# The first product of a conditioned-attention kernel, summed chunk by chunk as half weights land

## The chip, the cores and the metric

The kernel runs on one core of one Trainium2 chip. Its metric is the device time in microseconds (us) of one execution; the median of several executions is compared. The engines are named as in the profile: PE (TensorE, matmul), PEld (its weight loads), DVE (VectorE), ACT (ScalarE), POOL (GpSimd), SP (SyncE, which here only issues DMAs).

## The reference

Two layers run over `x` (4 batches of 1024 tokens, 512 wide). The first is an attention with a second, constant score; the second is a gated expert layer over 16 experts. Cut to what matters here:

```python
Q2 = X2 @ Wq2 + bq2
K2 = X2 @ Wk2 + bk2
V  = concat(X1e, X2) @ Wv + bv
A2 = einsum('bqd,bkd->bqk', Q2, K2) / sqrt(512)
A  = softmax(A2) - alpha * softmax(A1)      # X1 is one row per batch: softmax(A1) is constant
x  = x + einsum('bqk,bkd->bqd', A, V)
# second layer: a gate sigmoid(xr @ w_recept), and per token one of 16 experts
#   (relu(xk @ w_key[e])**2) @ w_value[e]; x = x + gate * that
```

The kernel never forms Q2 and K2 apart: it multiplies the two weights first, M = Wq2 times Wk2 transposed (scaled), and then takes z = x M and the scores z x. The term with bq2 comes in as a column `u_col`.

## The kernel before

All engine programs are written out by hand, each in its own queue order, with semaphores between them. A matmul of this kernel is made of three (`mm3`, lines 1160 to 1162): every operand is split into a rounded part (`_hi`, written by ACT) and the rest (`_lo`, written by DVE), and hi x hi, hi x lo and lo x hi are summed in one PSUM bank. So everything that PE multiplies goes first through PE transposes, an ACT pass (line 460) and a DVE pass (line 654 for transposed tiles, line 671 for M).

The start of the kernel, which the change touches, runs thus:

- SP (lines 343 to 374) issues the loads in queue order: both halves of the columns of Wq2, then both halves of Wk2 (four loads of 512 KB, semaphores `ld_wqk[0..3]`), the second half of batch 0's tokens into `x_in` (1 MB, `ld_x`), the token ids, six small loads (`ld_small`), and the upper half of Wv (`wv1_raw`). It then waits for the first four token transposes (`tr_done`) before it loads the other token half into the same `x_in`, and behind that the lower half of Wv and w_recept.
- PE (from line 1164) transposes the weights in eight groups of four 128x128 transposes (`tr_bank(0..7)`, all eight PSUM banks): the four chunks of Wq2 first, then the four of Wk2. Then come the four groups of token transposes (`transpose_x`, line 1184), and then M in four tiles, each summed over all four chunks at once (12 matmuls) into `out_bank(t)`, which are banks 6 and 7 in turn. Ahead of the fourth tile stand four small transposes of the four condition rows (line 1202, into `misc_ps`). Then PE waits for `misc_ok` and multiplies the condition rows with the upper half of Wv (line 1210, eight passes over 512 columns), then counts tokens by expert (lines 1215 to 1218, after `tot_ok`), transposes the other token half, and starts on z (`z_tiles`, lines 1160 to 1162 with `xT` and `m`), from where the first batch runs.
- ACT writes the hi parts in the same order: eight weight groups, four token groups, four tiles of M.
- DVE writes the lo parts and, between them, small work: the eight weight groups, the four token groups (`x_split(0, 0)`), the first tile of M (`m_split(0)`), then `wk_bq` with `u_col` (four passes, line 678, after `ld_small`), two small ops on alpha, `m_split(1)`, four linked ops on the token ids (lines 687 to 690), `m_split(2)`, sixteen compares into `onehot` (line 694), the copy of the transposed condition rows (`condT`, line 697, which sets `misc_ok`), `m_split(3)`, and the sums over `onehot` that set `tot_ok` (lines 700 to 704).

The bodies that the diff touches follow.

Of the kernel before, what the change touches and what calls it, by code (L numbers as in the profile page):

```python
# [5 lines left out]
F32 = mybir.dt.float32  # L6
# [4 lines left out]
ALU = mybir.AluOpType  # L11
AX = mybir.AxisListType

P = 128
# [4 lines left out]
def build(nc, A):  # L19
    B, S, D = A["x"].shape  # L20
# [3 lines left out]
    DC = D // P  # L24
# [6 lines left out]
    SCALE = 1.0 / float(D) ** 0.5  # L31
# [2 lines left out]
    KU = UNITS // 2  # L34
    LATE = 2
    LAG = 7
    GW = D + 2
    PAD = 8
    assert (D, J, FC, CT, E) == (512, 8, 8, 2, 16)
# [12 lines left out]
    with ExitStack() as ctx:  # L52
# [8 lines left out]
        ident = sb("ident", [P, P], F32)  # L61
# [25 lines left out]
        with ExitStack() as room:  # L87
            sbs = alloc(room)
            wq_raw = sbs("wq_raw", [P, DC, D], F32)
            wk_raw = sbs("wk_raw", [P, DC, D], F32)  # L90
# [5 lines left out]
        with ExitStack() as room:  # L96
# [3 lines left out]
            m_hi = sba("m_hi", [P, DC, D], F32R)  # L100
            m_lo = sba("m_lo", [P, DC, D], F32R)
# [9 lines left out]
            with ExitStack() as inner:  # L111
                sbs = alloc(inner)
                cond4 = sbs("cond4", [B, D], F32)
# [5 lines left out]
            with ExitStack() as inner:  # L119
                sbs = alloc(inner)  # L120
                wqT_hi = sbs("wqT_hi", [P, DC, D], F32R)
                wqT_lo = sbs("wqT_lo", [P, DC, D], F32R)
                wkT_hi = sbs("wkT_hi", [P, DC, D], F32R)
                wkT_lo = sbs("wkT_lo", [P, DC, D], F32R)
# [46 lines left out]
        ps = ctx.enter_context(nc.psum_tensor("ps", [P, 8, 512], F32))  # L171
        score_ps = ps[:, 0:2, :].rearrange("p a n -> p (a n)")
        row_ps = ps[:, 4, :]
        misc_ps = ps[:, 2, :]
        counts_ps = ps[:, 3, 0:B * E]
        total_ps = ps[:, 3, B * E:B * E + E]

        def tr_bank(n):
            return ps[:, n if n < TR0 else (0, 1, 4, 5)[(n - TR0) % 4], :]

        def wr_bank(g):
            return ps[:, 4 + g % 2, :]
# [4 lines left out]
        def out_bank(n):  # L187
            return ps[:, 6 + n % 2, :]
# [8 lines left out]
        ld_wqk = [sem(f"ld_wqk{i}") for i in range(4)]  # L197
        ld_x, ld_wv2, ld_wv1 = (sem(n) for n in ("ld_x", "ld_wv2", "ld_wv1"))
        ld_tok, ld_small, ld_brow, ld_wr = (sem(n) for n in ("ld_tok", "ld_small", "ld_brow", "ld_wr"))
# [6 lines left out]
        misc_done, misc_ok, u_ok = sem("misc_done"), sem("misc_ok"), sem("u_ok")  # L206
# [4 lines left out]
        tr_done, tr_hi, tr_lo = sem("tr_done"), sem("tr_hi"), sem("tr_lo")  # L211
        p_blocks, p_act, p_dve, p_hi, p_lo = (sem(n) for n in ("p_blocks", "p_act", "p_dve", "p_hi", "p_lo"))
        p_act_half, p_dve_half = sem("p_act_half"), sem("p_dve_half")
        out_done, out_hi, out_free = sem("out_done"), sem("out_hi"), sem("out_free")
# [28 lines left out]
        TR0, OUT0, HI0 = 8, 5, 4  # L243

        def TR(b, k):
            return TR0 + 2 * DC * b + k
# [23 lines left out]
        def half(p):  # L270
            return 1 - p
# [4 lines left out]

        L = NT - LAG
        POOL_GATES = (L, L + 1, L + 2)
# [61 lines left out]
        def _(sp):  # L340
            x_in_flat = x_in[:].rearrange("p j d -> p (j d)")
            for i, sem_half in enumerate(ld_wqk):
                raw, name, h = (wq_raw, wk_raw)[i // 2], ("Wq2", "Wk2")[i // 2], i % 2 * (D // 2)
                sp.dma_start(raw[:, :, h:h + D // 2], A[name][:, h:h + D // 2].rearrange("(c p) e -> p c e", p=P)
                             ).then_inc(sem_half, 16)
            sp.dma_start(x_in_flat, x_v[0][:, half(0) * JH * D:(half(0) + 1) * JH * D]).then_inc(ld_x, 16)
# [111 lines left out]
        def _(act):  # L458
            def hi(out, in_, done, bias=0.0, scale=1.0, func=ACT.Copy):
                nc.scalar.activation(out, in_, func, bias=bias, scale=scale).then_inc(done, 1)  # L460

            def tr_split(n, out):
                act.wait_ge(tr_done, n + 1)
                hi(out, tr_bank(n), tr_hi)
# [2 lines left out]
            nc.scalar.activation(warm[:], ident[:, 0:1], ACT.Copy)  # L467

            for k in range(2 * DC):
                tr_split(k, (wqT_hi, wkT_hi)[k // DC][:, k % DC, :])  # L470

            def x_split(b, p):
                h = half(p)
# [4 lines left out]
            x_split(0, 0)  # L478
            for k in range(DC):
                act.wait_ge(out_done, k + 1)  # L480
                hi(m_hi[:, k, :], out_bank(k), out_hi, scale=SCALE)

            def z_split(b, k0):
                for c in range(DC):
# [158 lines left out]
        def _(dve):  # L643
            chain = [0]

            def link(op):
                chain[0] += 1
                op.then_inc(dve_chain, 1)
                dve.wait_ge(dve_chain, chain[0])

            tt, ts, stt = nc.vector.tensor_tensor, nc.vector.tensor_scalar, nc.vector.scalar_tensor_tensor

            def lo(out, in_, hi_part, done):
                tt(out, in_, hi_part.bitcast(F32), ALU.subtract).then_inc(done, 1)  # L654

            for k in range(2 * DC):
                dve.wait_ge(tr_hi, k + 1)
                lo((wqT_lo, wkT_lo)[k // DC][:, k % DC, :], tr_bank(k), (wqT_hi, wkT_hi)[k // DC][:, k % DC, :], tr_lo)

            def x_split(b, p):  # L660
                h = half(p)
                for c in range(DC):
                    dve.wait_ge(tr_hi, TR(b, DC * p + c) + 1)
                    lo(xT_lo[:, c, h * SH:(h + 1) * SH], tr_bank(TR0 + DC * p + c),
                       xT_hi[:, c, h * SH:(h + 1) * SH], tr_lo)

            x_split(0, 0)

            def m_split(k):
                dve.wait_ge(out_hi, k + 1)  # L670
                stt(m_lo[:, k, :], out_bank(k), SCALE, m_hi[:, k, :].bitcast(F32), ALU.mult, ALU.subtract
                    ).then_inc(out_free, 1)

            m_split(0)

            dve.wait_ge(ld_small, 16 * 6)
            for t in range(DC):
                op = stt(wk_bq[:, t, :], wk_raw[:, t, :], SCALE, bq_row[:], ALU.mult, ALU.mult,
                         accum_out=u_col[:, t:t + 1])
# [1 line left out]
            dve.wait_ge(consts_ok, 1)  # L681
            link(ts(rest[:], alpha[:], -1.0, 1.0, ALU.mult, ALU.add))
            ts(mean_w[:], mean_w[:], alpha[:], None, ALU.mult).then_inc(mean_ok, 1)
            m_split(1)

            dve.wait_ge(ld_tok, 16)
            link(ts(e_int[:], tok[:], E - 1, None, ALU.bitwise_and))
            link(ts(tok[:], e_int[:], float(HASH_PRIME % E), None, ALU.mult))
            link(ts(e_int[:], tok[:], E - 1, None, ALU.bitwise_and))
            link(nc.vector.tensor_copy(e_f[:], e_int[:]))  # L690
            m_split(2)
            oh = onehot[:].rearrange("p b j e -> p (b j) e")
            for e in range(E):
                op = ts(oh[:, :, e], e_f[:], float(e), None, ALU.is_equal)
            link(op)
            dve.wait_ge(misc_done, 1)
            nc.vector.tensor_copy(condT[:].rearrange("p c b -> p (c b)"), misc_ps[:, 0:DC * B]).then_inc(misc_ok, 1)
            m_split(3)

            link(nc.vector.tensor_reduce(tot[:], onehot[:].rearrange("p b j e -> p b e j"), AX.X, ALU.add))  # L700
            link(nc.vector.memset(earlier[:], 0.0))
# [456 lines left out]
        def _(pe):  # L1158
            def mm3(out, l_hi, l_lo, r_hi, r_lo, start, stop):
                nc.tensor.matmul(out, l_hi, r_hi, start=start, stop=False)  # L1160
                nc.tensor.matmul(out, l_hi, r_lo, start=False, stop=False)  # L1161
                return nc.tensor.matmul(out, l_lo, r_hi, start=False, stop=stop)  # L1162

            pe.wait_ge(consts_ok, 1)
            for k in range(2 * DC):
                if k % 2 == 0:
                    pe.wait_ge(ld_wqk[k // 2], 16)
                raw = (wq_raw, wk_raw)[k // DC]
                for c in range(DC):
                    op = nc.tensor.transpose(tr_bank(k)[:, c * P:(c + 1) * P],  # L1170
                                             raw[:, c, (k % DC) * P:(k % DC + 1) * P], ident[:])
                op.then_inc(tr_done, 1)

            def transpose_x(b, p, first):
                pe.wait_ge(ld_x, 16 * (2 * b + p + 1))
                for c in range(DC):
                    if c == 0 and p == 0 and not first:
                        pe.wait_ge(exp_done, b * J)
                        pe.wait_ge(g_out, J * b - LAG)
                        pe.wait_ge(g_t_lo, J * b - LAG)  # L1180

                    pe.wait_ge(tr_lo, (1, 2, 5, 6)[c] if first and p == 0 else TR(b, DC * p + c) - 3)
                    for t in range(JH):
                        op = nc.tensor.transpose(tr_bank(TR0 + DC * p + c)[:, t * P:(t + 1) * P],  # L1184
                                                 x_in[:, t, c * P:(c + 1) * P], ident[:])
                    op.then_inc(tr_done, 1)

            transpose_x(0, 0, True)

            pe.wait_ge(tr_lo, 2 * DC)  # L1190
            for t in range(DC):
                if t >= 2:
                    pe.wait_ge(out_free, t - 1)
                for c in range(DC):
                    op = mm3(out_bank(t), wqT_hi[:, c, t * P:(t + 1) * P], wqT_lo[:, c, t * P:(t + 1) * P],
                             wkT_hi[:, c, :], wkT_lo[:, c, :], c == 0, c == DC - 1)
                op.then_inc(out_done, 1)
                if t == DC - 2:

                    pe.wait_ge(ld_small, 16 * 6)  # L1200
                    for c in range(DC):
                        op = nc.tensor.transpose(misc_ps[:, c * B:(c + 1) * B], cond4[:, c * P:(c + 1) * P],
                                                 ident[0:B, 0:B])
                    op.then_inc(misc_done, 1)

            pe.wait_ge(misc_ok, 1)
            pe.wait_ge(out_free, 3)
# [1 line left out]
            for c in range(DC):  # L1209
                op = nc.tensor.matmul(out_bank(4)[0:B, :], condT[:, c, :], wv1_raw[:, c, :],  # L1210
                                      start=(c == 0), stop=(c == DC - 1))
            op.then_inc(out_done, 1)

            pe.wait_ge(tot_ok, 1)
            nc.tensor.matmul(counts_ps, upper[:], tot[:].rearrange("p b e -> p (b e)"), start=True, stop=False)
            nc.tensor.matmul(counts_ps, ones[:], earlier[:, 0:B, :].rearrange("p b e -> p (b e)"),
                             start=False, stop=True)
# [207 lines left out]
```

## Time and profile before

| what | value |
|---|---|
| median of 3 executions | 1074.32 us (1073.56 to 1075.23) |
| profiled execution, its own time | 1074.06 us |
| its span in the trace | 1072.3 us, 15618 instructions |
| PE busy | 1034.4 us (96%) |
| DVE / ACT / POOL busy | 773.6 (72%) / 510.9 (48%) / 519.0 (48%) us |
| mean granted TensorE clock | 0.994 |

The busy shares are means over stages that differ. The change lies in the first 32 us of the span, so the timelines of that stretch, engine by engine, are what is to be read. In a timeline row the first number is the start and the second the duration, both in us from the span's start; what stands in brackets is the idle time of the engine just before the row and what ended it. The durations of neighbouring matmuls and of neighbouring vector passes overlap, so a rate is read from starts, not from durations.

### The profile page before, as it was taken

Reading aid. Unit: us, or ns where it says so; the run is one execution under the profiler, and the core shown is the slowest. Engines: PE = TensorE matmul, PEld = TensorE weight load, DVE = VectorE, ACT = ScalarE, POOL = GpSimd, SP = SyncE. Lnnn points to the kernel's source line nnn. Section 1 sums busy time; section 2 is a strip of 40 time slices with the busy share of each in tenths; the row PEclk is TensorE's granted clock in tenths of the full one; section 3 lists DMA queues with packets and bytes.
Section 4 is the critical chain, followed back from the end, with each engine's and each line's share of the span. In section 5 each row is a group of like instructions: output and inputs, shape, how many; then the busy total and the mean of one; then the engine's idle time right before and its main releaser. Section 6 shows DMA issues by size and latency. Waiting matters only on the chain.

```text
span 1072.3 us, 15618 instructions
## 1 busy us (share of the span) xinstructions
PE 1034.4 (96%) x5370; PEld 879.0 (82%) x5370; DVE 773.6 (72%) x1052; ACT 510.9 (48%) x884; POOL 519.0 (48%) x422
## 2 busy tenths in 40 slices
PE   7998998999999999999999999699999999999997
PEld 6786887888887888887888887589999999999996
DVE  5558588368589458598458588678778887788874
ACT  3334444244335234435324345266566765667653
POOL 0070555364365373455382548644454554445544
PEclk9999999999999999999999999899999999999999
DMA  8500012300132400132300331479999999999983
GB/s 305 196 12 0 21 40 83 143 1 10 40 138 79 147 10 11 40 119 78 122 17 11 118 118 40 149 196 287 251 272 242 244 280 245 275 246 259 266 224 41
DMA packets 140265, 144.16 MB, mean 134 GB/s; under 512 B 71720, under 2 KB 106536, under 8 KB 138168
## 3 DMA queue, kind: packets, MB, share of 16 engines
q1 hardware_dynamic: 129816, 116.22, 36.2%
q0 software_dynamic: 10400, 27.31, 10.0%
q8 instruction: 28, 0.46, 0.2%
q14 instruction: 21, 0.17, 0.1%
HBM read 108.86 MB, written 34.65 MB: 134 GB/s over the span
## 4 chain that ended last, share of the span: by engine, by line
PE 74%; DVE 16%; issue 4%; POOL 2%; ACT 1%; DMA 1%; POOLq 0%; SPq 0%; DVEq 0%; ACTq 0%
PE ps L1160 24%; PE ps L1162 24%; PE ps L1161 24%; DVE ps L780 4%; DVE prob_t L831 2%; DVE neg_max L826 2%; DVE pT_lo L654 2%; DVE xr L802 2%; DVE xr L800 2%; DVE x L766 1%; ACT prob L529 1%; PE ps L1184 1%; DMA x_in<-in_x 1%; PE ps L1291 1%; DVE xrT_lo L654 1%
## 5 line engine op out<-in xcount | busy, mean ns | idle before, releaser
L654 DVE TENSOR_TENSOR wu_lo<-w_raw,wu_hi 128x1024 fp32r<-128x1024 f32 x128 | 188.8, 1502 | 26.9 <-ACT wu_hi L460 26.3
L1121 POOL TENSOR_TENSOR h_lo<-hsq,h_hi 128x512 fp32r<-128x512 f32 x64 | 98.4, 1538 | 171.1 <-DVE hsq L936 171.1
L1160 PE MATMUL ps<-xe_hi,wu_hi 128*128 128x256 f32 x512 | 144.9, 283 | 0.2 <-DVE xe_lo L884 0.2
L1162 PE MATMUL ps<-xe_hi,wu_lo 128*128 128x256 f32 x512 | 144.9, 283 | 0.0
L1161 PE MATMUL ps<-xe_lo,wu_hi 128*128 128x256 f32 x512 | 144.9, 283 | 0.0
L460 ACT ACTIVATE wu_hi<-w_raw 128x1024 fp32r<-128x1024 f32 x128 | 129.8, 1049 | 0.0
L529 ACT ACTIVATE prob<-ps,neg_max 128x1024 f32<-128x1024 f32 x32 | 35.7, 1117 | 195.1 <-DVE neg_max L826 195.1
L780 DVE COPY ps<-prob_t 32x256 f32<-32x256 f32 (+1 forms) x288 | 114.9, 399 | 5.0
L494 ACT ACTIVATE ps<-prob_t 32x256 f32<-32x256 f32 (+1 forms) x288 | 101.9, 354 | 28.8 <-DVE prob_t L831 25.4
L1160 PE MATMUL ps<-v_hi,pT_hi 128*128 128x512 f32 x256 | 102.7, 401 | 10.6 <-DVE pT_lo L654 10.6
L1160 PE MATMUL ps<-xT_hi,z_hi 128*128 128x512 f32 x256 | 102.3, 400 | 2.6 <-ACT prob L529 2.6
L1162 PE MATMUL ps<-v_hi,pT_lo 128*128 128x512 f32 x256 | 100.5, 393 | 0.0
L1160 PE MATMUL ps<-wu_hi,h_hi 128*128 128x512 f32 x256 | 99.9, 390 | 0.6 <-POOL h_lo L1121 0.6
L1161 PE MATMUL ps<-v_lo,pT_hi 128*128 128x512 f32 x256 | 100.3, 392 | 0.0
L1162 PE MATMUL ps<-xT_hi,z_lo 128*128 128x512 f32 x256 | 100.0, 390 | 0.0
L1161 PE MATMUL ps<-wu_lo,h_hi 128*128 128x512 f32 x256 | 99.8, 390 | 0.0
L1162 PE MATMUL ps<-wu_hi,h_lo 128*128 128x512 f32 x256 | 99.6, 389 | 0.0
L1161 PE MATMUL ps<-xT_lo,z_hi 128*128 128x512 f32 x256 | 99.6, 389 | 0.0
L1160 PEld LDWEIGHTS ps<-xe_hi,wu_hi 128*128 128x128 f32 x512 | 98.2, 192 | 1.2 <-issue 0.6
L1161 PEld LDWEIGHTS ps<-xe_lo,wu_hi 128*128 128x128 f32 x512 | 98.2, 192 | 0.6
L1162 PEld LDWEIGHTS ps<-xe_hi,wu_lo 128*128 128x128 f32 x512 | 98.2, 192 | 0.0
L609 ACT ACTIVATE relu<-ps 128x512 f32<-128x512 f32 x64 | 38.3, 599 | 121.1 <-PE ps L1162 121.1
(184 smaller groups left out, 2370.4 us busy)
## 6 DMA issues: line engine op xcount, KB each, us to landing
w_raw<-in_L_cond_w_key SPq DMA_DIRECT2D x64, 512.0 KB, 7.8
w_raw<-in_L_cond_w_value SPq DMA_DIRECT2D x64, 512.0 KB, 5.7
g_row<-gate_slots SPq DMA_DIRECT2D x16, 514.0 KB, 5.6
x_in<-in_x SPq DMA_DIRECT2D x8, 1024.0 KB, 5.7
x<-in_x SPq DMA_DIRECT2D x4, 2048.0 KB, 8.9
out<-x SPq DMA_DIRECT2D x4, 2048.0 KB, 9.0
xrow<-xk_slots SPq DMA_DIRECT2D x64, 128.0 KB, 6.1
wv_raw<-in_L_cond_Wv SPq DMA_DIRECT2D x2, 1024.0 KB, 11.3
```

Of the source, the lines that this page charges most:

```text
L460: nc.scalar.activation(out, in_, func, bias=bias, scale=scale).then_inc(done, 1)
L494: op = nc.scalar.activation(out, in_, ACT.Copy)
L529: nc.scalar.activation(prob[:], score_ps, ACT.Exp, bias=neg_max[:, i:i + 1], accum_out=row_sum[:, i:i + 1]).then_inc(exp_done, 1)
L609: nc.scalar.activation(relu[:, g % 2, :], ps[:, 2 + g, :], ACT.Relu).then_inc(relu_ok, 1)
L654: tt(out, in_, hi_part.bitcast(F32), ALU.subtract).then_inc(done, 1)
L780: op = nc.vector.tensor_copy(*block_move(j % 4, 2 + j // 4, g))
L800: tt(row, before, tile(b, j), ALU.subtract).then_inc(xr_sub, 1)
L802: tt(row, row, mr_row[:], ALU.mult).then_inc(xr_mul, 1)
L1121: tt(h_lo[:, 2 * g:2 * g + 2, :].rearrange("p f n -> p (f n)"), hsq[:, g % 2, :], h_hi[:, 2 * g:2 * g + 2, :].rearrange("p f n -> p (f n)" ...
L1160: nc.tensor.matmul(out, l_hi, r_hi, start=start, stop=False)
L1161: nc.tensor.matmul(out, l_hi, r_lo, start=False, stop=False)
L1162: return nc.tensor.matmul(out, l_lo, r_hi, start=False, stop=stop)
```

## The change

- SP loads the halves by turns: first half of Wq2, first half of Wk2, second half of Wq2, second half of Wk2.
- PE runs 12 transposes of the identity (`WARM`) into a bank that is not yet in use, as soon as the constants are there.
- PE transposes the weights chunk by chunk (Wq2 chunk, Wk2 chunk), in four PSUM banks in turn, and adds one chunk's products to all four tiles of M at a time (`m_part(c)`, four banks of their own), with the next transposes between: four groups of transposes, `m_part(0)`, two, `m_part(1)`, two, `m_part(2)`, the token transposes, `m_part(3)`. All four tiles of M are thus finished in `m_part(3)`.
- The transposes of the condition rows stand behind `m_part(3)` and wait for `m_split(0)`, whose bank they take.
- DVE runs `wk_bq`, the ops on alpha and the ops on the token ids ahead of `x_split(0, 0)`; `onehot` and the four `m_split` follow, and `condT` stands behind all four.

The diff, cut to its core:

```diff
+    WARM = 12
...
         def tr_bank(n):
-            return ps[:, n if n < TR0 else (0, 1, 4, 5)[(n - TR0) % 4], :]
+            return ps[:, (0, 1, 4, 5)[n % 4], :]
+
+        def m_bank(t):
+            return ps[:, (2, 3, 6, 7)[t], :]
...
             for i, sem_half in enumerate(ld_wqk):
-                raw, name, h = (wq_raw, wk_raw)[i // 2], ("Wq2", "Wk2")[i // 2], i % 2 * (D // 2)
+                raw, name, h = (wq_raw, wk_raw)[i % 2], ("Wq2", "Wk2")[i % 2], i // 2 * (D // 2)
...
             for k in range(2 * DC):
                 dve.wait_ge(tr_hi, k + 1)
-                lo((wqT_lo, wkT_lo)[k // DC][:, k % DC, :], tr_bank(k), (wqT_hi, wkT_hi)[k // DC][:, k % DC, :], tr_lo)
+                lo((wqT_lo, wkT_lo)[k % 2][:, k // 2, :], tr_bank(k), (wqT_hi, wkT_hi)[k % 2][:, k // 2, :], tr_lo)
...
-            x_split(0, 0)
-
             def m_split(k):
                 dve.wait_ge(out_hi, k + 1)
-                stt(m_lo[:, k, :], out_bank(k), SCALE, m_hi[:, k, :].bitcast(F32), ALU.mult, ALU.subtract
+                stt(m_lo[:, k, :], m_bank(k), SCALE, m_hi[:, k, :].bitcast(F32), ALU.mult, ALU.subtract
                     ).then_inc(out_free, 1)
-
-            m_split(0)
...
             ts(mean_w[:], mean_w[:], alpha[:], None, ALU.mult).then_inc(mean_ok, 1)
-            m_split(1)
...
             link(nc.vector.tensor_copy(e_f[:], e_int[:]))
-            m_split(2)
+            x_split(0, 0)
             oh = onehot[:].rearrange("p b j e -> p (b j) e")
             for e in range(E):
                 op = ts(oh[:, :, e], e_f[:], float(e), None, ALU.is_equal)
             link(op)
+            for t in range(DC):
+                m_split(t)
             dve.wait_ge(misc_done, 1)
             nc.vector.tensor_copy(condT[:].rearrange("p c b -> p (c b)"), misc_ps[:, 0:DC * B]).then_inc(misc_ok, 1)
-            m_split(3)
...
+            for k in range(WARM):
+                nc.tensor.transpose(m_bank(3)[:, 0:P], ident[:], ident[:])
+
+            def transpose_w(k):
+                c = k // 2
+                pe.wait_ge(ld_wqk[2 * (c // 2) + k % 2], 16)
+                if k >= 4:
+                    pe.wait_ge(tr_lo, k - 3)
+                raw = (wq_raw, wk_raw)[k % 2]
+                for t in range(DC):
+                    op = nc.tensor.transpose(tr_bank(k)[:, t * P:(t + 1) * P], raw[:, t, c * P:(c + 1) * P], ident[:])
                 op.then_inc(tr_done, 1)
+
+            def m_part(c):
+                pe.wait_ge(tr_lo, 2 * c + 2)
+                for t in range(DC):
+                    op = mm3(m_bank(t), wqT_hi[:, c, t * P:(t + 1) * P], wqT_lo[:, c, t * P:(t + 1) * P],
+                             wkT_hi[:, c, :], wkT_lo[:, c, :], c == 0, c == DC - 1)
+                    if c == DC - 1:
+                        op.then_inc(out_done, 1)
...
-                    pe.wait_ge(tr_lo, (1, 2, 5, 6)[c] if first and p == 0 else TR(b, DC * p + c) - 3)
+                    pe.wait_ge(tr_lo, TR(b, DC * p + c) - 3)
...
+            for k in range(4):
+                transpose_w(k)
+            m_part(0)
+            transpose_w(4)
+            transpose_w(5)
+            m_part(1)
+            transpose_w(6)
+            transpose_w(7)
+            m_part(2)
             transpose_x(0, 0, True)
...
+            m_part(3)
+
+            pe.wait_ge(out_free, 1)
+            pe.wait_ge(ld_small, 16 * 6)
+            for c in range(DC):
+                op = nc.tensor.transpose(misc_ps[:, c * B:(c + 1) * B], cond4[:, c * P:(c + 1) * P], ident[0:B, 0:B])
+            op.then_inc(misc_done, 1)
 
             pe.wait_ge(misc_ok, 1)
             pe.wait_ge(out_free, 3)
...
             pe.wait_ge(tot_ok, 1)
+            pe.wait_ge(out_free, 2)
```

ACT's loops over the weight groups and over M take the same new indices and banks.

## Rows read from the trace of the kernel before

**Rows 1.** Page, chain that ended last: shares of the span by engine.
```profile
PE 74%; DVE 16%; issue 4%; POOL 2%; ACT 1%; DMA 1%; POOLq 0%; SPq 0%; DVEq 0%; ACTq 0%
```
**Rows 2.** Timeline of SP, 0 to 35 us: issues of loads.
```profile
0.82 1.00 SPq L344 DMA_DIRECT2D wq_raw<-in_L_cond_Wq  x2
1.86 1.06 SPq L344 DMA_DIRECT2D wk_raw<-in_L_cond_Wk  x2
...
14.22 0.33 SPq L361 DMA_DIRECT2D x_in<-in_x  x1
```
**Rows 3.** Tiles wq_raw, wk_raw, x_in in turn, 0 to 60 us: load issue to landing.
```profile
DMA to landing us min/median/max: 4.3/4.8/5.3
...
DMA to landing us min/median/max: 6.3/6.7/7.2
...
DMA to landing us min/median/max: 5.0/8.0/9.2
```
**Rows 4.** Timeline of PE, 0 to 35 us.
```profile
5.25 3.57 PE L1170 MATMUL ps<-ident,wq_raw 128*128 128x128 f32 x16 [5.25 <-DMA wq_raw<-in_L_cond_Wq]
8.66 2.09 PE L1170 MATMUL ps<-ident,wk_raw 128*128 128x128 f32 x16
12.22 1.96 PE L1184 MATMUL ps<-ident,x_in 128*128 128x128 f32 x16 [1.48 <-DMA x_in<-in_x]
13.94 0.48 PE L1160 MATMUL ps<-wkT_hi,wqT_hi 128*128 128x512 f32 x1
...
16.80 0.39 PE L1160 MATMUL ps<-wkT_hi,wqT_hi 128*128 128x512 f32 x1
...
25.61 3.60 PE L1210 MATMUL ps<-wv_raw,condT 128*4 128x512 f32 x8
...
31.53 0.48 PE L1160 MATMUL ps<-xT_hi,m_hi 128*128 128x512 f32 x1
```
**Rows 5.** Timeline of ACT, 0 to 35 us.
```profile
2.73 0.20 ACT L467 ACTIVATE warm<-ident 128x1 f32<-128x1 f32 x1 [0.63 <-POOL mean_w L980]
6.38 0.60 ACT L460 ACTIVATE wqT_hi<-ps 128x512 fp32r<-128x512 f32 x1 [3.44 <-PE ps L1170]
```
**Rows 6.** Timeline of DVE, 0 to 35 us.
```profile
10.10 2.47 DVE L654 TENSOR_TENSOR wkT_lo<-ps,wkT_hi 128x512 fp32r<-128x512 f32 x4
...
18.24 0.68 DVE L678 SCALAR_TENSOR_TENSOR wk_bq<-wk_raw,bq_row 128x512 f32<-128x512 f32 x1
...
21.07 0.68 DVE L671 SCALAR_TENSOR_TENSOR m_lo<-ps,m_hi 128x512 fp32r<-128x512 f32 x1
21.67 0.17 DVE L687 TENSOR_SCALAR e_int<-tok 128x32 int32<-128x32 int32 x1
...
22.31 0.18 DVE L690 CAST e_f<-e_int 128x32 f32<-128x32 int32 x1
...
23.75 1.47 DVE L694 TENSOR_SCALAR onehot<-e_f 128x32 f32<-128x32 f32 x16
25.25 0.17 DVE L697 COPY condT<-ps 128x16 f32<-128x16 f32 x1
...
28.82 0.17 DVE L704 TENSOR_TENSOR earlier<-earlier,tot 128x16 f32<-128x16 f32 x1
```
**Rows 7.** Timeline of PE around two idle times, later in the span.
```profile
99.11 0.50 PE L1160 MATMUL ps<-xT_hi,z_hi 128*128 128x512 f32 x1 [2.56 <-ACT prob L529]
...
171.27 1.91 PE L1184 MATMUL ps<-ident,x_in 128*128 128x128 f32 x16
175.45 0.47 PE L1160 MATMUL ps<-v_hi,pT_hi 128*128 128x512 f32 x1 [2.28 <-DVE pT_lo L654]
...
176.08 0.63 PE L1162 MATMUL ps<-v_hi,pT_lo 128*128 128x512 f32 x1
...
179.40 0.40 PE L1161 MATMUL ps<-v_lo,pT_hi 128*128 128x512 f32 x1
```
**Rows 8.** Windows of 0.5 us: busy PE, PEld, DVE, ACT, POOL; PEclk; DMA; GB/s.
```profile
176.50:177.00 0.50, 0.50 (x3) 0.39 (x2) 0.47 (x3) 0.34 (x2) 0.50 (x1) 0.50 0.97 410
```

More of the change, by code:

```diff
@@ L469, in _ @@
             for k in range(2 * DC):
-                tr_split(k, (wqT_hi, wkT_hi)[k // DC][:, k % DC, :])
+                tr_split(k, (wqT_hi, wkT_hi)[k % 2][:, k // 2, :])
             def x_split(b, p):
@@ L480, in _ @@
                 act.wait_ge(out_done, k + 1)
-                hi(m_hi[:, k, :], out_bank(k), out_hi, scale=SCALE)
+                hi(m_hi[:, k, :], m_bank(k), out_hi, scale=SCALE)
             def z_split(b, k0):
@@ L1164, in _ @@
             pe.wait_ge(consts_ok, 1)
[L1165 to L1171, printed above, removed]
-                op.then_inc(tr_done, 1)
+            for k in range(WARM):
[8 more added lines that the diff above has]
+                    op = nc.tensor.transpose(tr_bank(k)[:, t * P:(t + 1) * P], raw[:, t, c * P:(c + 1) * P], ident[:])
+                op.then_inc(tr_done, 1)
+            def m_part(c):
[5 more added lines that the diff above has]
+                        op.then_inc(out_done, 1)
             def transpose_x(b, p, first):
@@ L1186, in transpose_x @@
                     op.then_inc(tr_done, 1)
-            transpose_x(0, 0, True)
[L1190 to L1204, printed above, removed]
+            for k in range(4):
[7 more added lines that the diff above has]
+            m_part(2)
+            transpose_x(0, 0, True)
+            m_part(3)
[4 more added lines that the diff above has]
+            op.then_inc(misc_done, 1)
             pe.wait_ge(misc_ok, 1)
```

## The prediction

> **What bounds the kernel now.** First the shares of the chain that ended last: PE 74%, DVE 16% [rows 1]. So the end is set by PE's queue order, and by DVE where PE waits for it. Next the timeline of PE over the first 32 us [rows 4], since all edits lie there: weight transposes from 5.25, token transposes at 12.22 behind their load, M from 13.94, the condition product at 25.61, first matmul of z at 31.53. From 12.22 on PE has no idle time of note. What follows 31.53 takes its data from this stretch, and the loads that it needs are landed or issued behind it; nothing there is tied to an absolute time. I therefore measure the change by one number: by how much the start at 31.53 moves. I expect that shift to reach the end undiminished. Last I read DVE's timeline of the same stretch [rows 6], because the change reorders DVE and lets PE wait for its last step.
>
> **Loads by turns.** The four halves are issued at 0.82, about 1.32, 1.86 and about 2.41 (two to a row) [rows 2] and land 4.3, 5.3, 6.3 and 7.2 us later [rows 3], so at 5.1, 6.6, 8.2 and 9.6. Sizes and order of the issues stay, so I take the same four times for Wq2 first, Wk2 first, Wq2 second, Wk2 second. The token half stays behind them (12.2). Cost: nothing.
>
> **Idle transposes.** The constants are there at 2.7, when ACT's first instruction starts [rows 5]. Sixteen transposes took 3.57 us at first and 2.09 us from 8.66 on [rows 4]: 0.22 and 0.13 each. Twelve at 0.22 take 2.6 us, to 5.4, about when the first half lands (5.1): up to 0.2 us in the way, no more. They end the slow stretch sooner: the weight transposes alone ended it after some 3 us before.
>
> **M chunk by chunk, on PE.** A warm group of four transposes takes 0.43 us (sixteen from 12.22 to 13.94), twelve matmuls 2.86 us (13.94 to 16.80) [rows 4]. From a group's end to ACT's start lie 0.25 us (5.25 plus 4 x 0.22, against 6.38), then ACT takes 0.60 [rows 5] and DVE 0.62 (2.47 for four) [rows 6]. The Wk2 group of chunk 0 runs from 6.65 to 7.1, its lo part is done at 8.6, and m_part(0) runs from 8.65 to 11.5. Two groups: 12.35. m_part(1): 15.2. Two groups: 16.1. m_part(2): 18.95; its own wait ended long before. Token transposes (1.72): 20.7. m_part(3): 23.5. Before, M ended just ahead of 25.61. So PE alone gains 2.1 us.
>
> **The same on DVE.** DVE cannot start its small work until the lo part of the last weight group. That group is transposed only behind m_part(1), ends at 16.1, and with 0.25, two ACT passes that queue up, and DVE's 0.62 its lo part lets DVE go on at 17.7. From there, in DVE's new order:
> - wk_bq, alpha and mean_w: 2.83 us (18.24 to 21.07), so 20.55;
> - four ops on the token ids: 0.85 (three steps from 21.67 to 22.31, and a fourth), so 21.4;
> - four token lo parts: 2.47, so 23.85 (their transposes are done at 20.7, ACT keeps ahead);
> - onehot: 1.50 (23.75 to 25.25), so 25.35;
> - four m_split at 0.60 (21.07 to 21.67): 2.40, so 27.75;
> - condT and the handoff to PE: 0.36 (25.25 to 25.61 in rows 4), so 28.1.
>
> All DVE prices are from [rows 6]. Before, three of the m_split and the small work lay beside M's matmuls; now all four m_split stand behind onehot, and condT behind them. PE is done with M at 23.5 and starts the condition product at 28.1 where it started at 25.61: **2.5 us later**, not 2.1 sooner. The rest of PE's way to z, 5.9 us, stays. The sums for `tot_ok` come behind condT: before they ended at 29.0, 3.7 us after condT's start with one m_split among them; the condition product ends 3.9 us after condT's start, so they stay covered, and lose the 0.1 by which PE waited for them. Net: +2.4 us.
>
> **Waits moved or added.** The transposes of the condition rows wait for m_split(0), done at 26.0, and take some 0.4 us; they are ready before condT asks. DVE's wait for the small loads comes at 17.7 instead of 18.24, where DVE showed no idle time [rows 6]: the loads were landed by 18.24, so this costs 0 to 0.55 us. I take 0, because SP's later loads no longer compete. Behind that wait stand the token lo parts and all m_split. SP's load of the other token half waits for the token transposes: issued at 20.7 instead of 14.22 [rows 2], and landing 5.0 to 9.2 us later [rows 3], by 29.9. PE wants it at about 32. Behind it on SP stand the loads of Wv's lower half and w_recept, used after z. Hidden, with 2 us of cover; without that cover it would cost what is late.
>
> **The clock.** PE now idles from 23.5 to 26.0 and, after some small transposes, from 26.4 to 28.1. The trace has an idle time of 2.56 us ahead of 99.11 after which matmuls stayed at the fast rate. But after sixteen transposes from 171.27 and then 2.28 us idle, the matmuls from 176.08 on took the slow rate, eight of them 3.32 us until 179.40 [rows 7], at a granted clock of 0.50, the 1.2 GHz level [rows 8]. Eight at the fast rate (2.86/12 each) are 1.9, so that fall cost 1.4 to 1.5 us. The new stretch of 4.6 us has far less in it than that of 171.27, so I hold the fall for likelier than not. Bounds: 0, and 5.2 us if both the condition product (3.5) and the token transposes (1.7) run at half speed throughout. I take 1.5, from the nearest row.
>
> **Sum.** 1074.06 (profiled execution, 0.26 below the median of 1074.32) + 2.4 + 1.5 = **1078.0 us**.
>
> **Rivals.**
> - *Chain without a fall of the clock.* The small transposes keep the clock up, or the idle time falls apart as at 99.11. 1074.06 + 2.4 = 1076.5.
> - *DVE keeps up (not slower).* One mechanism: DVE has done all its small work before M's last tile is there. Then the wait for condT follows M's end: 23.5 + 0.25 + 0.60 + 0.60 + 0.36 = 25.3, against 25.61: 0.3 us sooner, 1073.8. For it speaks that DVE was idle for 1 to 2 us at a time in this stretch; against it that its work behind the last weight group adds up to 10.4 us while PE needs 7.4 from there. It decides at a last weight lo part 2.5 us earlier than 17.7. It also shows how little is to be had: the 2.1 us gained on PE can't pass condT.
> - *The loads don't change places in time.* The first half of Wk2 lands no sooner than before (8.2): m_part(0), and all behind it, 1.5 us later. 1079.5. Against it: landings in issue order [rows 3].
> - *The idle transposes don't count.* Before, PE did only transposes from 5.25 on and went from 0.22 to 0.13 us each [rows 4], so they did end the slow stretch. If idle ones don't, Wk2's group ends 0.4 later and some 3 us of M run slow, 1.5 more: 1079.9. The Trainium skill ("TensorE: Matmul & The Clock Gate", Part 4: PE-mode transpose) says that transposes don't count as PE activity for the clock. The early rows speak against it, the fall after 171.27 for it.
>
> **How the numbers follow.** Forecast 0.55 (1077.2 to 1079.2, as the clock costs 0.8 to 2.8); chain without a fall 0.20; DVE keeps up 0.10; loads 0.08; idle transposes 0.07. The range runs from 1075.4 (between the covered chain and the bare one) to 1080.2. About 0.2%, 2.1 us, is what a measurement of this kernel can tell from no change, so slower begins at 1076.5. Slower: 0.52 of the forecast, half of the bare chain, 0.13 of the last two: 0.75. Same: the other half, 0.03, 0.02 and 0.05 of DVE keeping up: 0.20. Faster: 0.05.
>
> **What would show it.** Right: m_part(3) ends near 23.5, DVE without idle time from 17.7 to condT, condT's start near 27.7, the condition product at 28.1 with PE idle ahead of it, its passes at 0.86 instead of 0.43 us while the granted clock is 0.5, z at 34 or later. Wrong: condT that waits for m_split(3) on ACT rather than on DVE, or a second token half that holds PE behind the counts. The prediction also falls if a later stage takes the shift up.

## The result and the profile after

| | kernel before | changed kernel |
|---|---|---|
| median, seven executions each | 1074.74 us | 1078.15 us |
| lowest and highest | 1073.24 to 1076.18 | 1076.71 to 1079.41 |
| profiled execution, and its span | 1074.06, 1072.3 | 1077.06, 1075.3 |

The ratio is 1.0029, with a 95% interval from 1.0019 to 1.0039: slower by 3.4 us, where 1078.0 us and 3.7 us over the median of that time had been forecast.

The page of the changed kernel looks like that of before. First its part 1 (busy time, share and instructions of each engine), then the shares of the chain that ended last, next to [rows 1]:

```profile
PE 1040.2 (97%) x5382; PEld 882.3 (82%) x5382; DVE 771.9 (72%) x1052; ACT 511.1 (48%) x884; POOL 521.4 (48%) x422
...
PE 73%; DVE 17%; issue 4%; POOL 3%; ACT 2%; DMA 1%; POOLq 0%; DVEq 0%; ACTq 0%
```

PE counts 5.8 us more busy time. The twelve small transposes that were added make up 2.8 of it (first row below), so matmuls ran slower somewhere. The timeline of PE in the changed kernel shows where (start, duration, engine, line, and in brackets the idle time before, with what ended it):

```profile
2.76 2.82 PE L1168 MATMUL ps<-ident 128*128 128x128 f32 x12 [2.76 <-POOL mean_w L981]
5.37 1.06 PE L1177 MATMUL ps<-ident,wq_raw 128*128 128x128 f32 x4
6.28 0.69 PE L1177 MATMUL ps<-ident,wk_raw 128*128 128x128 f32 x4
6.80 0.60 PE L1177 MATMUL ps<-ident,wq_raw 128*128 128x128 f32 x4
...
8.44 0.50 PE L1161 MATMUL ps<-wkT_hi,wqT_hi 128*128 128x512 f32 x1 [0.60 <-DVE wkT_lo L659]
...
18.52 1.91 PE L1198 MATMUL ps<-ident,x_in 128*128 128x128 f32 x16
...
22.78 0.39 PE L1163 MATMUL ps<-wkT_hi,wqT_lo 128*128 128x512 f32 x1
25.71 0.41 PE L1217 MATMUL ps<-ident,cond 4*128 4x4 f32 x4 [2.55 <-DVE m_lo L674]
27.58 4.92 PE L1224 MATMUL ps<-wv_raw,condT 128*4 128x512 f32 x8 [1.46 <-DVE condT L699]
32.43 0.43 PE L1230 MATMUL ps<-tot,upper 128*128 128x64 f32 x2
...
34.82 0.48 PE L1161 MATMUL ps<-xT_hi,m_hi 128*128 128x512 f32 x1
```

Against [rows 4]: M's last matmul starts at 22.78, so M is done at 23.0, 2.5 us sooner than before. Then PE waits twice, 2.55 us for the first tile of m_lo and 1.46 us for condT, both from DVE. The condition product starts at 27.58 instead of 25.61. It then takes 4.85 us until the counts at 32.43; before it took some 3.5. z starts at 34.82 instead of 31.53, **3.3 us later**. DVE's timeline gives the reason for the waits:

```profile
16.78 0.68 DVE L659 TENSOR_TENSOR wkT_lo<-ps,wkT_hi 128x512 fp32r<-128x512 f32 x1
17.38 0.68 DVE L679 SCALAR_TENSOR_TENSOR wk_bq<-wk_raw,bq_row 128x512 f32<-128x512 f32 x1
...
21.07 2.48 DVE L659 TENSOR_TENSOR xT_lo<-ps,xT_hi 128x512 fp32r<-128x512 f32 x4
23.47 1.46 DVE L694 TENSOR_SCALAR onehot<-e_f 128x32 f32<-128x32 f32 x16
24.96 2.48 DVE L674 SCALAR_TENSOR_TENSOR m_lo<-ps,m_hi 128x512 fp32r<-128x512 f32 x4
27.37 0.16 DVE L699 COPY condT<-ps 128x16 f32<-128x16 f32 x1
```

None of these rows has an idle time in brackets: from the last weight group's lo part at 16.78 to condT at 27.37 DVE works without a break, and PE waits for its last step. And the windows of 0.5 us (PE, PEld, DVE, ACT and POOL busy, then the granted clock, the DMA share and GB/s) give the reason for the slow product:

```profile
26.00:26.50 0.50, 0.12 (x2) 0.03 (x1) 0.50 (x2) 0.00 (x0) 0.00 (x0) 1.00 1.04 401
26.50:27.00 0.50, 0.00 (x0) 0.00 (x0) 0.50 (x2) 0.00 (x0) 0.00 (x0) 0.87 1.02 369
...
28.00:28.50 0.50, 0.50 (x2) 0.11 (x1) 0.44 (x1) 0.00 (x0) 0.00 (x0) 0.50 0.95 340
...
30.50:31.00 0.50, 0.50 (x2) 0.09 (x1) 0.00 (x0) 0.00 (x0) 0.00 (x0) 1.00 0.27 102
```

The granted clock falls to 0.50 (1.2 GHz) in PE's idle time, shortly before 27, and is back at 1.00 by 30.5. The part of the product in between runs at half speed.

The shift is then carried through. Starts in the two traces of one matmul each, z, the first mean row (line 1274 before), the first matmul behind a 1.3 us wait at about 163, and the first expert matmul:

| | z | mean row | 163 | experts |
|---|---|---|---|---|
| before | 31.53 | 89.99 | 162.93 | 705.57 |
| changed | 34.82 | 93.27 | 166.21 | 708.55 |
| difference | 3.29 | 3.28 | 3.28 | 2.98 |

### The profile page after: what moved, and what is told of

It reads as the page before. It is cut to its first block, busy times and chain, and to the rows that moved or that the text cites. A ratio compares the mean times of both kernels' runs of the same rounds, so it can differ in the third digit from the quotient of the medians.

```text
span 1075.3 us, 15647 instructions
## 1 busy us (share of the span) xinstructions
PE 1040.2 (97%) x5382; PEld 882.3 (82%) x5382; DVE 771.9 (72%) x1052; ACT 511.1 (48%) x884; POOL 521.4 (48%) x422
## 3 DMA queue, kind: packets, MB, share of 16 engines
q0 software_dynamic: 10400, 27.31, 10.2%
## 4 chain that ended last, share of the span: by engine, by line
PE 73%; DVE 17%; issue 4%; POOL 3%; ACT 2%; DMA 1%; POOLq 0%; DVEq 0%; ACTq 0%
PE ps L1161 24%; PE ps L1163 23%; PE ps L1162 23%; DVE ps L781 4%; DVE prob_t L832 2%; DVE pT_lo L659 2%; DVE neg_max L827 2%; DVE xr L803 2%; DVE xr L801 1%; DVE x L767 1%; ACT prob L534 1%; PE ps L1198 1%; PE ps L1306 1%; DVE xrT_lo L659 1%; DMA gate_slots<-g_sb,scat_idx 1%
## 5 line engine op out<-in xcount | busy, mean ns | idle before, releaser
L499 ACT ACTIVATE ps<-prob_t 32x256 f32<-32x256 f32 (+1 forms) x288 | 101.9, 354 | 28.9 <-DVE prob_t L832 25.4
```

What stands on the lines that cost most here:

```text
L499: op = nc.scalar.activation(out, in_, ACT.Copy)
```

## The experiments

Theory: DVE's work behind the last weight group sets the start of the condition product, which costs 2 us, and the fall of the clock in the idle time that this opens costs 1.3 us more. Rivals: the product is slow for another reason; the wait on DVE hides another that is nearly as late; it is the place of M's parts, or DVE's order alone. In the diffs the changed kernel is the base unless another is named. Each ratio is against the kernel before, measured on the same chip.

### The clock: PE kept busy in its idle time

```diff
             m_part(3)
+            def keep_busy(n):
+                for k in range(n):
+                    nc.tensor.matmul(tr_bank(0), wqT_hi[:, 0, 0:P], wkT_hi[:, 0, :], start=True, stop=True)
+            pe.wait_ge(tr_lo, TR0 + 1)
+            keep_busy(10)
             pe.wait_ge(out_free, 1)
...
             op.then_inc(misc_done, 1)
+            keep_busy(5)
             pe.wait_ge(misc_ok, 1)
```

> The changed kernel, with PE kept busy in the two idle times ahead of the condition product: ten extra matmuls of 128x512 after M (from about 23.0, once bank 0 is free, to 25.3) and five after the transposes of the condition rows (26.1 to 27.3). Their results are not used; all that the reference needs is still computed. Theory (DVE's chain sets the start of the condition product, and the fall of the clock adds to it): the start stays at 27.6, the granted clock stays at 1.00 from 23 to 35, the product takes 3.5 us instead of 4.85, z starts 1.35 us sooner than in the changed kernel (about 33.5), and the time is about 2.0 us over the kernel before, a ratio of about 1.0018. Rival (the product is slow for another reason, such as the loads that run beside it): it still takes 4.85, ratio 1.003.

PE timeline of this kernel:

```profile
23.00 2.43 PE L1216 MATMUL ps<-wkT_hi,wqT_hi 128*128 128x512 f32 x10
...
27.60 3.60 PE L1231 MATMUL ps<-wv_raw,condT 128*4 128x512 f32 x8
...
33.52 0.48 PE L1161 MATMUL ps<-xT_hi,m_hi 128*128 128x512 f32 x1
```

One window of 0.5 us of it, in the product:

```profile
28.00:28.50 0.50, 0.50 (x3) 0.13 (x2) 0.46 (x1) 0.00 (x0) 0.00 (x0) 1.00 0.99 348
```

The start of the product has not moved (27.60), the clock stays at 1.00, the product takes 3.5 us again, and z comes 1.3 us sooner. The DMA traffic beside the product is the same (348 GB/s against 340), so it was not the loads. The ratio was 1.0001 (0.9993 to 1.0010), lower than expected. So the changed kernel and this one were run together on another chip:

> The changed kernel itself, unchanged, as the measure for the run beside it. Theory: the condition product starts at 27.6 with PE idle ahead of it, the clock falls in that idle time in this execution too, z starts at 34 to 35, ratio 1.002 to 1.004 against the kernel before. Rival (the fall seen in the first trace was chance): no fall, the product takes 3.5 us, z at 33.4, and the ratio is nearer to 1.002.

> The changed kernel with PE kept busy in its two idle times, once more, on the chip of the run beside it. If the fall of the clock costs what the two traces show, it is 1.3 us under the changed kernel, a ratio 0.0012 lower; if the first measurement (1.0001 against 1.0029) was right as it stands, 2.8 us, 0.0026 lower.

Measured: the changed kernel 1.0028 (1.0018 to 1.0037), this one 1.0016 (1.0007 to 1.0025). The difference of 0.0012, 1.3 us, is what the traces show, though the two intervals overlap; the first ratio of 1.0001 is not explained. In the second trace of the changed kernel the clock fell too, at about 27.5: the product ran from 27.82 to 32.87, and z started at 35.26.

### DVE's work: the tokens' ops in DVE's idle time

`token_work()` holds the ops on the token ids and the compares that are taken out further down.

```diff
             for k in range(2 * DC):
+                if k == 6:
+                    token_work()
                 dve.wait_ge(tr_hi, k + 1)
...
-            link(ts(e_int[:], tok[:], E - 1, None, ALU.bitwise_and))
...
-            for e in range(E):
-                op = ts(oh[:, :, e], e_f[:], float(e), None, ALU.is_equal)
-            link(op)
```

> The changed kernel, with the four ops on the token ids and the sixteen compares moved on DVE into the idle time between the sixth and the seventh weight group (13.9 to 16.2). All is computed. Theory (the sum of DVE's work behind the last weight group sets the start of the condition product): that work is 2.35 us shorter, condT starts at about 25.0 instead of 27.4, the condition product at 25.2 instead of 27.6; PE's idle time shrinks to under 2 us and the clock does not fall, which gives another 1.35; z starts at about 31.0, 3.7 us sooner than in the changed kernel, and the time is level with the kernel before (0.5 us under it, ratio 0.9995). Rival (the wait on DVE only replaced another that is nearly as late, such as PE's own work or the small loads): it moves by less than 1 us, ratio 1.002 to 1.003.

The ratio was 0.9987 (0.9977 to 0.9997): the whole loss is gone, and a little more. The trace was less good than expected: the product starts at 26.05 where 25.2 was expected, and z comes 0.4 us later than in the kernel before, although the median is 1.1 us lower. The start alone does not explain that median. Timeline of DVE and PE:

```profile
18.21 0.69 DVE L693 SCALAR_TENSOR_TENSOR wk_bq<-wk_raw,bq_row 128x512 f32<-128x512 f32 x1 [0.33 <-DMA mr_row<-in_L_cond_time_maa_r]
...
26.05 3.60 PE L1229 MATMUL ps<-wv_raw,condT 128*4 128x512 f32 x8 [1.47 <-DVE condT L704]
...
31.97 0.47 PE L1166 MATMUL ps<-xT_hi,m_hi 128*128 128x512 f32 x1
```

Here wk_bq starts at 18.21, held by the last of the small loads. That load is the term that I had put at 0. Two more kernels, run together, go after it: this one again, and one in which wk_bq, the ops on alpha and the wait for the small loads stand behind the sums over onehot, off the way to condT.

```diff
-            dve.wait_ge(ld_small, 16 * 6)
-            for t in range(DC):
-                op = stt(wk_bq[:, t, :], wk_raw[:, t, :], SCALE, bq_row[:], ALU.mult, ALU.mult,
...
             for t in range(DC):
                 m_split(t)
...
             tt(earlier[:, B, :], earlier[:, B - 1, :], tot[:, B - 1, :], ALU.add).then_inc(tot_ok, 1)
+            dve.wait_ge(ld_small, 16 * 6)
+            for t in range(DC):
+                op = stt(wk_bq[:, t, :], wk_raw[:, t, :], SCALE, bq_row[:], ALU.mult, ALU.mult,
...
```

> Built on the kernel with the tokens' work early: the four wk_bq passes and the two ops on alpha, with DVE's wait for the small loads, go behind the sums over onehot. All is computed. Theory (the sum of DVE's work behind the last weight group sets the start, and the part by which the kernel with the tokens' work early missed its 25.2 came from that wait): the token lo parts start as soon as ACT has them (19.8), condT is at 24.7 and the condition product at 24.9, whenever the small loads land before 23; no fall of the clock; z at 30.7, 0.8 us sooner than in the kernel before, ratio 0.9985 to 0.9995. Rival (the start is held by something beside DVE's sum): the condition product stays at 25.8 or later.

> The kernel with the tokens' work early, once more, beside the run above. Its first trace had z 0.4 us later than the kernel before, its median 0.9987. If the wait for the small loads in that trace was a late case, this trace starts the condition product between 25.2 and 26.1, and the ratio lies between 0.998 and 1.000; if the first median was chance, at 1.000.

With wk_bq late, the timeline of DVE and PE:

```profile
20.12 2.48 DVE L659 TENSOR_TENSOR xT_lo<-ps,xT_hi 128x512 fp32r<-128x512 f32 x4 [2.28 <-ACT xT_hi L465]
...
24.91 0.16 DVE L696 COPY condT<-ps 128x16 f32<-128x16 f32 x1
...
25.13 3.60 PE L1230 MATMUL ps<-wv_raw,condT 128*4 128x512 f32 x8 [1.27 <-DVE condT L696]
...
31.05 0.48 PE L1167 MATMUL ps<-xT_hi,m_hi 128*128 128x512 f32 x1
```

The product starts at 25.13 (24.9 expected), z at 31.05 (30.7), and the ratio is 0.9976 (0.9964 to 0.9987), better than expected: z comes 0.5 us sooner than in the kernel before, the median is 1.9 us lower, and the rest of that gain is not explained. Now DVE is idle for 2.28 us ahead of the token lo parts, and the chain starts with ACT's token pass. So each stretch that was taken out of DVE's sum moved condT: 27.4 with all, 25.8 and 25.4 without the tokens' ops, 24.9 without wk_bq as well.

The kernel with the tokens' ops early, again: 0.9988 (0.9978 to 0.9999). Its start of the product lay at 25.60, inside what was expected, but in this execution the clock fell, and in the first it had not. z came 1.7 us later than in the kernel before, and yet the execution took no longer (1074.01 us against 1074.06), since the stretch from z to the first expert matmul took 672.4 us for 674.0. Timeline of PE:

```profile
25.60 5.29 PE L1229 MATMUL ps<-wv_raw,condT 128*4 128x512 f32 x8 [1.47 <-DVE condT L704]
...
33.22 0.47 PE L1166 MATMUL ps<-xT_hi,m_hi 128*128 128x512 f32 x1
```

The same window of 0.5 us in the first execution and then, in the second fence, in this one. The idle times of PE ahead of the product were 0.64 and 1.47 us in the first and 0.19 and 1.47 us in this one, so the clock fell in the execution with less idle time:

```profile
26.50:27.00 0.50, 0.50 (x3) 0.16 (x2) 0.42 (x2) 0.00 (x0) 0.00 (x0) 1.00 1.06 414
```

```profile
26.50:27.00 0.50, 0.50 (x2) 0.00 (x0) 0.39 (x3) 0.00 (x0) 0.00 (x0) 0.50 1.03 360
```

### The place of M's parts: M tile by tile again

```diff
-            for k in range(4):
+            for k in range(2 * DC):
                 transpose_w(k)
-            m_part(0)
...
-            m_part(2)
             transpose_x(0, 0, True)
-            m_part(3)
+            pe.wait_ge(tr_lo, 2 * DC)
+            for t in range(DC):
+                for c in range(DC):
+                    op = mm3(m_bank(t), wqT_hi[:, c, t * P:(t + 1) * P], wqT_lo[:, c, t * P:(t + 1) * P],
+                             wkT_hi[:, c, :], wkT_lo[:, c, :], c == 0, c == DC - 1)
+                op.then_inc(out_done, 1)
```

> The changed kernel, with M put back to tile by tile behind all weight and token transposes, while loads, idle transposes, banks and DVE's new order stay. All is computed. Theory (DVE's small work is late because the last weight group stands behind two parts of M): the last weight lo part is done at about 12.7 as in the kernel before, the small work lies beside M, M ends at about 25, the last m_split at 26.3, and the condition product starts at about 26.7 at a clock that does not fall: z at about 32.5, 1.0 us later than in the kernel before, ratio 1.0009. Rival (DVE's new order alone sets it, wherever M's parts stand): the condition product starts at 27.5 or later with a fall of the clock, ratio 1.003.

Timeline of DVE and PE of this kernel:

```profile
16.80 0.69 DVE L679 SCALAR_TENSOR_TENSOR wk_bq<-wk_raw,bq_row 128x512 f32<-128x512 f32 x1 [4.08 <-DMA mr_row<-in_L_cond_time_maa_r]
...
27.03 5.29 PE L1222 MATMUL ps<-wv_raw,condT 128*4 128x512 f32 x8 [1.47 <-DVE condT L699]
```

The ratio was 1.0004 (0.9994 to 1.0013), near the 1.0009 expected, but the trace does not bear out the reason given. DVE had the last weight group's lo part early and then sat idle for 4.08 us until the small loads had landed at 16.80. From there the same sum of work ran to a start at 27.03, only 0.55 us ahead of the changed kernel, and in this execution (1077.28 us, the slowest of twelve) the clock fell as well. So the rival is nearer to the trace: with DVE's new order and small loads that land at 16.8, the earliest of the three landings that the traces show, the product starts at about 27, wherever M's parts stand. What the medians gain here may come from executions without a fall; that was not shown.

### A version that uses what PE gained

Built on the kernel with the tokens' ops early:

```diff
-        misc_ps = ps[:, 2, :]
+        misc_ps = ps[:, 5, :]
+        cond_ps = ps[:, 5, :]
...
             op.then_inc(u_ok, 1)
+            dve.wait_ge(misc_done, 1)
+            nc.vector.tensor_copy(condT[:].rearrange("p c b -> p (c b)"), misc_ps[:, 0:DC * B]).then_inc(misc_ok, 1)
...
             m_part(2)
+            pe.wait_ge(tr_lo, 2 * DC)
+            pe.wait_ge(ld_small, 16 * 6)
+            for c in range(DC):
+                op = nc.tensor.transpose(misc_ps[:, c * B:(c + 1) * B], cond4[:, c * P:(c + 1) * P], ident[0:B, 0:B])
+            op.then_inc(misc_done, 1)
             transpose_x(0, 0, True)
             m_part(3)
...
-            pe.wait_ge(misc_ok, 1)
-            pe.wait_ge(out_free, 3)
+            pe.wait_ge(tr_lo, TR0 + DC)
             pe.wait_ge(ld_wv1, 16)
...
                 z_tiles(b, 0)
+                if b == 0:
+                    count_tokens()
```

> Built on the kernel with the tokens' work early: the condition rows are transposed ahead of the token transposes, into bank 5, and DVE copies them right behind wk_bq; the condition product goes into bank 5 and starts straight behind M; the counts by expert stand behind the first tiles of z. All is computed. Theory (PE gained some 2.5 us on M, and lost it only because the condition product waits for all of DVE's small work): M ends at about 23.0 as in the changed kernel, the condition product runs from 23.0 to 26.5, the token transposes follow with a short wait for the product's copy, z starts at about 28.4 and, the counts' 0.7 us added behind it, the time is about 2.4 us under the kernel before, ratio 0.9978. Rival (z cannot use it, since M's lo parts or the other token half come too late): z starts at 30 or later, ratio 0.999 to 1.000.

> The kernel with the condition product straight behind M, once more on the chip of the runs above: z at 29, 2.4 us sooner, less the counts behind z's first tiles (0.7): ratio 0.998. The first measurement gave 0.9969 with an interval of 0.0014 to either side.

Timeline of PE in the first trace of this kernel:

```profile
18.88 0.41 PE L1225 MATMUL ps<-ident,cond 4*128 4x4 f32 x4
...
23.86 3.60 PE L1233 MATMUL ps<-wv_raw,condT 128*4 128x512 f32 x8
...
29.10 0.47 PE L1167 MATMUL ps<-xT_hi,m_hi 128*128 128x512 f32 x1
```

The condition product starts straight behind M, without an idle time, and z 2.4 us ahead of the kernel before (0.7 us later than expected). The ratios were 0.9969 (0.9955 to 0.9983) and 0.9975 (0.9964 to 0.9986), so it beats both kernels, the one before by some 0.25%. It is level with the kernel with wk_bq late (0.9976), although z comes 2 us sooner here and only the counts, 0.7 us, were moved behind it; that is not explained either.

### The idle transposes

The changed kernel without them (`WARM = 0`), and the kernel before with them alone, one execution each.

> The changed kernel without the twelve identity transposes. Theory: the first four weight groups run at the slow rate of 0.22 us a transpose, the lo part of chunk 0 is done at about 8.7 instead of 8.2, and m_part(0), the last weight lo part, condT and z all come about 0.5 us later than in the changed kernel. Rival (transposes do not end the slow stretch): M's first matmuls are slow as well, and all comes 1.5 to 2 us later. Rival (the idle transposes are worth nothing): no shift.

> The kernel before with the twelve identity transposes alone. Theory: the weight transposes run at the fast rate from about 5.4, but M still waits for the token half that lands at 12.2, so M starts at 13.9 and z at 31.5 as before. Rival (the weights set M's start): M starts up to 1.5 us sooner.

Timeline of PE and DVE in the changed kernel without them:

```profile
4.53 1.09 PE L1177 MATMUL ps<-ident,wq_raw 128*128 128x128 f32 x4 [4.53 <-DMA wq_raw<-in_L_cond_Wq]
...
8.44 0.50 PE L1161 MATMUL ps<-wkT_hi,wqT_hi 128*128 128x512 f32 x1
8.78 0.40 PE L1162 MATMUL ps<-wkT_lo,wqT_hi 128*128 128x512 f32 x1
...
18.33 0.69 DVE L679 SCALAR_TENSOR_TENSOR wk_bq<-wk_raw,bq_row 128x512 f32<-128x512 f32 x1 [0.80 <-DMA mr_row<-in_L_cond_time_maa_r]
```

The execution took 1078.98 us. M starts at 8.44, and in nine traces of kernels that sum M chunk by chunk with idle transposes it starts between 8.36 and 8.70. The first halves landed alike: that of Wq2 3.6 us after its issue here and 3.5 to 4.0 there, that of Wk2 4.5 here and 4.5 to 4.9 there. So no gain of the idle transposes shows, as the last rival has it. With them PE starts on the first half only at 5.37, when they are through, although in the first trace it had landed at 4.8. M's second matmul follows after 0.34 us here, as at 8.44 to 8.78 with them, so the weight transposes alone had ended the slow stretch. And the idle transposes do not reliably end it sooner. PE in the second trace of the kernel with the tokens' ops early, which has them:

```profile
7.07 1.06 PE L1182 MATMUL ps<-ident,wq_raw 128*128 128x128 f32 x4
7.92 0.97 PE L1182 MATMUL ps<-ident,wk_raw 128*128 128x128 f32 x4
```

The first of these groups still takes 0.85 us to the start of the next, the slow rate, 4.3 us after the first idle transpose. z was late in the kernel without idle transposes (36.09) mainly because the small loads held DVE until 18.33, for 0.80 us; the clock fell in its product too.

In the kernel before (1073.69 us) they change nothing that matters: M still waits for the token half. Timeline of PE of that kernel:

```profile
11.90 1.97 PE L1186 MATMUL ps<-ident,x_in 128*128 128x128 f32 x16 [1.49 <-DMA x_in<-in_x]
13.62 0.47 PE L1160 MATMUL ps<-wkT_hi,wqT_hi 128*128 128x512 f32 x1
```

M starts 1.72 us behind the token transposes as in [rows 4]; z came at 31.20 because that load landed 0.3 us sooner.

## Why the prediction was right

- **Loads by turns.** Held. The first half of Wk2 was in use at 6.28 (6.6 forecast); the rival in which it lands no sooner falls. The new order of the loads buys nothing without M's parts: with M tile by tile M starts at 13.79, where it had started at 13.94.
- **Idle transposes.** Their use was put too high. In the first trace of the changed kernel the Wk2 group at 6.28 took 0.52 us until the next group and the groups behind it 0.44, so the slow stretch had ended. But over the eleven traces with idle transposes it ended anywhere between 6 and 8.4 us, and without them at about 8.5 (kernel before) and 7.9. They stood 0.5 us in the way of the first half, not 0.2 at most; that cost nothing in the first trace, where PE then waited for Wk2's half. The slow M that the rival in which they don't count had priced never came: M's matmuls ran at the fast rate in every trace, though PE had done nothing but transposes until then. So the early rows, read by their durations, speak against the rule of the Trainium skill ("TensorE: Matmul & The Clock Gate", Part 4) that was weighed here, in this trace as in that of before. The granted clock reads 1.00 throughout that stretch, at the slow rate too, so its rows do not say whether the slow stretch is the clock.
- **M on PE.** 23.0 where 23.5 was forecast: m_part(0) began 0.2 us sooner, and the transposes between the parts took 0.3 us less in all.
- **DVE's chain.** Held, term by term: 17.38 for 17.7, 21.07 for 21.4, 24.96 for 25.35, 27.37 for 27.75; the sum from wk_bq to the condition product was 10.2 us for 10.4. Of the 0.5 us by which the product came early, 0.3 is in the chain's start and 0.15 in the handoff from condT (0.21 us for 0.36). That DVE sets the start is shown by the kernels that take work out of the sum.
- **The clock.** Held: it fell in all three traces of a kernel with this idle time (twice the changed kernel, once the one without idle transposes), and in neither of the two with PE kept busy. Taken at 1.5; 1.3 us in the first trace, 1.5 in the second. The reason given, how little PE does in the 4.6 us, is not shown to be what decides: the clock also fell beside the product with 1.66 us idle ahead of it and held with 2.11 (the two traces with the tokens' ops early).
- **The sum.** z 3.3 us later in the first trace and 3.7 in the second, for 3.9; the times 3.4 and 3.1 us.
- **The wait for the small loads** was mis-sized. Put at 0, with a bound of 0.55 us read from one execution, it was 0 in both traces of the changed kernel, but 0.33 and 0.80 us in two other kernels with the same wait. One execution in which a load is already there is no bound for the next. The reason given for 0, that SP's later loads no longer compete, is not borne out: with M tile by tile SP issued the other token half at 14.06, ahead of the small loads' landing, and theirs is the earliest of the three landings that the traces show (16.80).
- **DVE keeps up** named a limit for what can be gained with condT in that place, 25.3, and with wk_bq late the product started at 25.13. The nearness is in part luck: in that trace DVE works without a break from the token lo parts at 20.12 to condT, and does not wait for M's last tile as the rival had it. That the 2.1 us on PE can't pass condT held too; it took moving condT to use them.
- **The second token half** was covered, as forecast: issued at 20.46, and the transposes at 33.12 show no wait for it.
- One sentence of the argument fell: that it is the last weight group, behind two parts of M, which makes DVE late. With M tile by tile that group was early and the product still started at 27.03, since the small loads held the same chain. By these two traces either is enough to set it.

## What to carry to other kernels

When a product is summed chunk by chunk, all its tiles finish at the end together, and the engine that splits them gets its work in one piece; add up that engine's queue from the last input to the hand-over before counting what the matmul engine gains. Work that nobody waits for must not stand ahead of a hand-over: taking twenty small ops out of DVE's chain was worth 1.5 to 2 us of the start, and moving the hand-over itself used the gain. An idle time of PE costs more than its length if the clock falls in it or just behind it; fifteen matmuls into a free bank held the clock up in both traces that had them.

## What the runs showed of the hardware

Whether the clock falls differs from execution to execution at the same idle time. In the kernel before, 2.56 us of idle time ahead of 99.11 left matmuls at the fast rate [rows 7], and the forecast used that as evidence on what such an idle time does. In the first trace of the changed kernel the same place looks thus, in the timeline of PE and in a window of 0.5 us:

```profile
102.39 0.79 PE L1161 MATMUL ps<-xT_hi,z_hi 128*128 128x512 f32 x1 [2.55 <-ACT prob L534]
102.98 0.63 PE L1162 MATMUL ps<-xT_lo,z_hi 128*128 128x512 f32 x1
```

```profile
102.50:103.00 0.50, 0.50 (x2) 0.40 (x3) 0.50 (x1) 0.00 (x0) 0.00 (x0) 0.50 0.00 0
```

The granted clock was at 0.50 around this place in ten of the thirteen traces of this study, in three of them only about 1 us after the matmuls had gone on, and at 1.00 in the other three (the kernel before, and one execution each of two other kernels). Such falls later in the span move an execution by 1 to 2 us: from z to the first expert matmul it took 674.0 us in the kernel before and 675.9 with PE kept busy (second execution), though nothing in that stretch was changed. Single traces are therefore compared up to a stage, not by their ends.

The small loads, in the same order each time, held DVE until 16.80, 18.21 and 18.33 in three executions, and were there by 17.38 in another. Most of that spread of 1.5 us arises before the loads are under way, in SP's issuing of them. The last of the six in the timeline of SP, first with M tile by tile (landed by 16.80), then without idle transposes (18.33):

```profile
6.73 0.43 SPq L360 DMA_DIRECT2D mr_row<-in_L_cond_time_maa_r  x1
```

```profile
7.62 0.86 SPq L360 DMA_DIRECT2D mr_row<-in_L_cond_time_maa_r  x1
```

It was issued at 7.93 in the execution that held DVE until 18.21. From issue to DVE's start that makes 10.1, 10.7 and 10.3 us.
